# ScalarE takes over the last output tile of the linear layer, and VectorE alone checks its last weight pieces

## The edit

ScalarE's two squares and the two TensorE products on their sums go, and VectorE looks at l8 and l9 as well, in one instruction of 128 words. VectorE adds the rows of the third part ahead of this look and of the maximum; before, both narrow parts were added after it. The fourth sum is opened on TensorE with an identity product of its `x1` rows (fp32, 128x128), so it holds the residual, and ScalarE copies it to `out_t` and stores it. The threshold of the flag changes with its meaning.

```diff
--- before.py
+++ after.py
@@ -105,7 +105,6 @@
 
         EARLY_LOADS = PAIRS + 1
         STORE_PIECE = 7
-        LATE = 2
         w0_abs = sb("w0_abs", [P, D], BF16)
         w1_abs = onehot
         square = sb("square", [P, 2, 2 * PAIR * OWN], BF16)
@@ -113,7 +112,6 @@
         mean_squares = sb("mean_squares", [P, NT])
         rms = sb("rms", [P, NT])
         sumsq = sb("sumsq", [P, PAIRS // 2])
-        late_sumsq = sb("late_sumsq", [P, LATE])
         known_bad = sb("known_bad", [P, 1])
         bad = sb("bad", [P, 1])
         peak = sb("peak", [P, 3])
@@ -195,6 +193,7 @@
         squared = sem("squared")
         y_ready = sem("y_ready")
         out_ready = sem("out_ready")
+        last_ready = sem("last_ready")
         bad_ready = sem("bad_ready")
         bad_summed = sem("bad_summed")
 
@@ -373,22 +372,22 @@
                 gate_and_up(j, 0, OWN, True)
 
             for i, (first, n, c) in enumerate(WL_PARTS):
+                if c == 1 and first == 0:
+                    t, c0, c1 = Y_PARTS[-1]
+                    pe.matmul(y_ps[-1], ident[:, :], x1[:, t, c0:c1], start=True, stop=False)
                 pe.wait_ge(wl_loaded[i], 16)
                 for t in range(OT):
                     for k in range(first, first + n):
                         if t == 0 and k % PAIR == 0:
                             pe.wait_ge(acts_ready, k // PAIR + 1)
+                        opened = c * OT + t == len(Y_PARTS) - 1
                         mm = pe.matmul(y_ps[c * OT + t], acts8[:, k, t * P:(t + 1) * P], w8_linear[c][:, k, :],
-                                       start=(k == 0), stop=(k == HB - 1))
+                                       start=(k == 0 and not opened), stop=(k == HB - 1))
                     if first + n == HB:
                         mm.then_inc(y_ready, 1)
 
             pe.wait_ge(bad_ready, 1)
-            pe.matmul(ok_ps[0:1, 0:1], bad[:, 0:1], ones[:, 0:1], start=True, stop=False)
-            for i in range(LATE):
-                pe.wait_ge(squared, PAIRS // 2 + i + 1)
-                mm = pe.matmul(ok_ps[0:1, 0:1], late_sumsq[:, i:i + 1], ones[:, 0:1], start=False, stop=(i == LATE - 1))
-            mm.then_inc(bad_summed, 1)
+            pe.matmul(ok_ps[0:1, 0:1], bad[:, 0:1], ones[:, 0:1], start=True, stop=True).then_inc(bad_summed, 1)
 
         def scalar_program(act):
             A = nc.scalar
@@ -470,13 +469,10 @@
             for i in range(PAIRS // 2):
                 act.wait_ge(acts_ready, 2 * i + 2)
                 sum_squares(i, acts8[:, 2 * i * PAIR:2 * (i + 1) * PAIR, :].rearrange("p k n -> p (k n)"))
-            for i in range(LATE):
-                values, loaded = weights(f"l{len(WL_PARTS) - LATE + i}")
-                act.wait_ge(loaded, 16)
-                act.wait_ge(squared, PAIRS // 2 + i)
-                A.activation(square[:, 0, 0:values.shape[1]], values, ACT.Square, accum_out=late_sumsq[:, i:i + 1]).then_inc(squared, 1)
             t, c0, c1 = Y_PARTS[-1]
-            act.wait_ge(out_ready, len(Y_PARTS))
+            act.wait_ge(y_ready, len(Y_PARTS))
+            A.copy(out_t[:, t, c0:c1], y_ps[-1]).then_inc(last_ready, 1)
+            act.wait_ge(last_ready, 1)
             act.dma_start(T["out"][t * P:(t + 1) * P, c0:c1], out_t[:, t, c0:c1]).then_inc(stored, 16)
 
         def vector_program(dve):
@@ -645,13 +641,15 @@
                 dve.wait_ge(weights(piece)[1], 16)
             see_words(w8_linear[1][:, 0:8, :].rearrange("p k d -> p (k d)"))
             see("l7")
+            add_rows(2)
+            for piece in ("l8", "l9"):
+                dve.wait_ge(weights(piece)[1], 16)
+            see_words(w8_linear[1][:, 12:16, :].rearrange("p k d -> p (k d)"))
             step(V.tensor_reduce(big[:, :], seen[:, 0:256], AX.X, ALU.max))
             V.scalar_tensor_tensor(out=bad[:, :], in0=big[:, :], scalar=BIG_SCALE, in1=known_bad[:, :],
                                    op0=ALU.mult, op1=ALU.add).then_inc(bad_ready, 1)
-            add_rows(2)
-            add_rows(3)
             dve.wait_ge(bad_summed, 1)
-            V.tensor_scalar(bad_flag[0:1, 0:1], ok_ps[0:1, 0:1], SQUARES_MAX, 0.5, ALU.is_lt, ALU.is_lt).then_inc(flag_ready, 1)
+            V.tensor_scalar(bad_flag[0:1, 0:1], ok_ps[0:1, 0:1], 1.0, 0.5, ALU.is_lt, ALU.is_lt).then_inc(flag_ready, 1)
 
         sync_program(nc.sync)
         gpsimd_program(nc.gpsimd)
```

## The computation

```python
def layer(x, ctx, ...):
    x = x + gat(ctx, layernorm(x), W0, ..., W1, ...)     # x1 in the kernel
    xn = layernorm(x)
    gate = qdot(xn, w_gating[0])                         # qdot: both sides cast to fp8 e4m3, bf16 out
    up = qdot(xn, w_gating[1])
    return x + qdot(gelu(gate) * up, w_linear)           # hidden 2048, features 512
```

## Where the time went without the edit

| what | value |
|---|---|
| median of three runs | 56.7 us |
| profiled execution, its own time | 56.61 us |
| its span on the slowest core (4) | 55.2 us |
| spans of the eight cores | 53.4 to 55.2 us |
| PE, DVE, ACT busy | 85%, 69%, 59% |
| landing of the narrow stores after issue: SyncE's, ScalarE's (core 4) | 1.6 us, 1.7 us |
| ScalarE's Exp of 128x256 fp32 from PSUM | 383 ns |
| ScalarE's square of 128x256 fp8 (l8, l9) | 416 ns, and 187 ns to read the sum |
| weight loads of the narrow pieces wait for DMA, core 4, from 50.0 us | 0.20, 0.20 and 0.25 us |
| core 1: last L381 product ends, last look (L503) ends, flag (L654) starts | 51.54, 51.16, 52.19 us |

### One profiled run, no edit

One profiled execution on the slowest core, in us unless ns is written; L12 is line 12 of the kernel. 1 busy time (PEld: TensorE's weight loads), 2 busy tenths in 40 slices (PEclk: granted clock), 3 DMA queues, 4 the chain that ended last, 5 costly groups with the idle time before them and its releaser, 6 DMA issues.

```text
span 55.2 us, 1105 instructions; the slowest of 8 cores (53.4 to 55.2 us)
## 1 busy us (share of the span) xinstructions
PE 47.0 (85%) x391; PEld 36.6 (66%) x392; DVE 38.3 (69%) x103; ACT 32.4 (59%) x66; POOL 13.2 (24%) x33
## 2 busy tenths in 40 slices
PE   2999995989999987997919999999999686679920
PEld 2999974866756856883709999888887253237610
DVE  0700889596089199469841988999999999149970
ACT  0900827032399668025924799999999999600520
POOL 4300008998000000400049999200000000000000
DMA  0479999989999999999999999999999999992264
GB/s 0 82 220 288 277 269 322 344 145 89 85 85 90 88 88 74 83 86 93 88 85 83 93 77 74 98 72 87 86 89 80 88 85 81 85 76 15 60 228 107
DMA packets 3752, 6.41 MB, mean 116 GB/s; under 512 B 673, under 2 KB 2209, under 8 KB 3618
## 3 DMA queue, kind: packets, MB, share of 16 engines
q0 software_dynamic: 2592, 3.15, 72.2%
q1 hardware_dynamic: 1008, 3.12, 19.2%
q10 hardware_dynamic: 146, 0.07, 0.6%
HBM read 15.24 MB, written 0.52 MB: 285 GB/s over the span
## 4 chain that ended last, share of the span: by engine, by line
PE 34%; DMA 32%; DVE 18%; POOL 6%; issue 3%; ACT 3%; DVEq 0%
DMA f_w_linear<-wl 32%; PE f_bank L266 11%; PE f_bank L323 7%; PE f_bank L271 4%; PE f_bank L308 4%; PE f_bank L315 3%; POOL f_w_linear L247 3%; PE f_bank L286 3%; DVE f_x L558 2%; DVE f_x_less L555 2%; DVE f_bn L563 2%; DVE f_seen L503 2%; DVE f_xq L572 2%; POOL f_rms L258 2%; DVE f_e L632 2%
## 5 line engine op out<-in xcount | busy, mean ns | idle before, releaser
L351 PE MATMUL f_bank<-f_x_T,f_w_gating 128*128 128x256 fp8e4 (+1 forms) x160 | 14.4, 251 | 0.0
L351 PEld LDWEIGHTS f_bank<-f_x_T,f_w_gating 128*128 128x128 fp8e4 x160 | 13.0, 98 | 1.3
L381 PE MATMUL f_bank<-f_w_linear,f_acts 128*128 128x384 fp8e4 (+1 forms) x64 | 8.2, 274 | 1.9 <-DMA f_w_linear<-wl 1.8
L381 PEld LDWEIGHTS f_bank<-f_w_linear,f_acts 128*128 128x128 fp8e4 x64 | 4.6, 98 | 5.5 <-DMA f_w_linear<-wl 4.0
L323 PE MATMUL f_bank<-s_W,f_h_T 128*128 128x256 f32 x32 | 7.7, 390 | 0.0
L266 PE MATMUL f_bank<-f_idle 128*128 128x128 bf16 x66 | 6.3, 285 | 1.0 <-DVE f_idle L512 1.0
L266 PEld LDWEIGHTS f_bank<-f_idle 128*128 128x128 bf16 x66 | 6.0, 135 | 1.0 <-DVE f_idle L512 1.0
L323 PEld LDWEIGHTS f_bank<-s_W,f_h_T 128*128 128x128 f32 x32 | 5.6, 190 | 1.5 <-DVE f_h_T L548 0.5
L247 POOL DMA_DIRECT2D f_w_gating<-wg x8 | 4.6, 607 | 6.5 <-DMA s_x_t<-x 6.5
L503 DVE SCALAR_TENSOR_TENSOR f_seen<-f_w_gating,f_seen 128x512 uint32<-128x512 uint32 x8 | 5.5, 684 | 0.0
L247 POOL DMA_DIRECT2D f_w_linear<-wl x10 | 5.4, 545 | 0.0
(11 more groups left out here) (93 smaller groups left out, 58.9 us busy)
## 6 DMA issues: line engine op xcount, KB each, us to landing
f_w_gating<-wg POOLq DMA_DIRECT2D x8, 256.0 KB, 17.6
s_x_t<-x SPq DMA_DIRECT2D x2, 512.0 KB, 5.9
s_W<-W SPq DMA_DIRECT2D x1, 1024.0 KB, 11.2
f_w_linear<-wl POOLq DMA_DIRECT2D x3, 192.0 KB, 15.6
s_first<-first SPq DMA_DIRECT2D x1, 546.0 KB, 8.5
out<-f_e SPq DMA_DIRECT2D x2, 192.0 KB, 2.0
f_w_linear<-wl POOLq DMA_DIRECT2D x2, 96.0 KB, 17.4
f_w_linear<-wl POOLq DMA_DIRECT2D x3, 64.0 KB, 17.9
```

Of the source, the lines that this page charges most:

```text
L351: mm = pe.matmul(dst[j % 2][:, i * OWN + r0:i * OWN + r1], w[:, g, k, i * P:(i + 1) * P], x_T[:, k, r0:r1], start=(k == 0), stop=(k == KD ...
L381: mm = pe.matmul(y_ps[c * OT + t], acts8[:, k, t * P:(t + 1) * P], w8_linear[c][:, k, :], start=(k == 0), stop=(k == HB - 1))
```

## On the chip

The edit cost 1.8% of the run time.

The changed kernel takes 57.22 us (median of four runs, 57.05 to 57.42) against 56.74 us: ratio 1.018, 95% interval 1.012 to 1.025. It is slower; a small gain, 56.4 us, had been forecast. Measured again later it took 56.68 us against 56.28: ratio 1.012, interval 1.007 to 1.018. The sign is the same in all of them.

What follows compares the result with a forecast made beforehand. The last store's landing was taken to end the span, the flag having 0.9 us of slack. Stores 0.7 us earlier, cut to 0.4 by the flag, gave 0.3 over the slowest cores: 56.7 - 0.3 = 56.4 us, range 55.95 to 56.75.

Steps and rivals of the forecast that it cites:

- ScalarE's copy takes 0.3 us and its store goes out 0.7 us earlier: Fourth part's store chain: a 128x128 copy of about 0.3 us, store near 52.8 instead of 53.5, landing near 54.5 us.
- The addition and the look move the flag by 0.5 us: VectorE before the maximum: addition 282 ns, new look 292 ns, gaps some 0.62 us; `bad` to flag 0.28 instead of 0.38.
- Where TensorE's third sum is late, VectorE waits for it and the flag moves more: Cores where TensorE ends after the look at l7: on core 1 the flag moves 0.75 us, only 0.15 us gained.
- The opening product vanishes in the waits for the pieces: TensorE's fp32 opener of the fourth sum should be absorbed in waits of 0.20, 0.20 and 0.25 us.
- The flag has 0.9 us of slack, so 0.5 us of it are free and the end comes 0.4 us earlier: Program end: SyncE waits 0.9 us for stores after the flag; flag 0.5 us later takes over, gain 0.4 instead of 0.7.
- The stores, 0.7 us earlier, free the end: Last landings: fourth part near 54.5 us, 0.7 us earlier, third about 54.4; the old landing ended the span at 55.2.
- a late third sum: Strongest slower case: opener not absorbed, third sum 0.4 us late, flag over 0.9 us later, slack spent, time 56.9 us.

Runs made afterwards that it cites:

- the store part alone: Kernel before plus fourth sum opened with residual rows on TensorE, copied and stored by ScalarE, VectorE's fourth addition dropped, flag unmoved; 56.33 against 56.52 us, ratio 1.001.

## Looking back

### Why the prediction was wrong

The main cause: the change makes the flag later, and the end of the program counts from the flag. On six of the eight cores the flag starts 0.43 us later after the looks at the narrow pieces (2.20 us against 1.77), over all eight 0.6 us later after the last weight packet. The time less the longest of the eight spans, the rest, rose from 1.43 to 1.88 us, and that rest plus the mean span, which scatters less than the time, by 0.55 us. With nothing done to the kernel before but the flag delayed by 0.6 us, the rest rose to 1.95 us and rest plus mean span by 0.57 us; with the flag delayed by 1.2 us the latter rose by 1.06 us, and the time by 2.3% (57.51 against 56.28 us). In the profiled executions of the kernel before, the changed one and five variants, the time is 3.05 to 3.16 us after the start of the latest flag of any core in all but one; the exception, 3.40 us, is the variant that leaves out the looks and has its flag ahead of both last stores.

Point by point:

- *ScalarE's copy takes 0.3 us and its store goes out 0.7 us earlier.* Right. The copy took 0.27 us; the store was issued at 52.88 us, 1.10 us after the start of the looks against 1.82 before.
- *The addition and the look move the flag by 0.5 us.* Right in its terms: 0.29 us and 0.28 us, and from the end of `bad` to the flag 0.28 us instead of 0.38, as forecast. On the six cores where VectorE did not wait it came to 0.43 us.
- *Where TensorE's third sum is late, VectorE waits for it and the flag moves more.* Right: VectorE waited 0.43 and 0.73 us there on cores 0 and 4, and their flags started 2.59 and 2.90 us after the looks began. They were not the slowest cores.
- *The opening product vanishes in the waits for the pieces.* Held: it took 0.38 us of TensorE, a wait of 0.23 us for a piece stood behind it as before, and with opener, copy and early store alone the kernel took 56.33 against 56.52 us, ratio 1.001.
- *The flag has 0.9 us of slack, so 0.5 us of it are free and the end comes 0.4 us earlier.* This step failed. The 0.9 us was SyncE's wait for the stores, that is the slack of one engine on its way to its last instruction. The others load the flag too, branch, and then the queues fetch instructions, from 1.6 us after the start of the flag's load (1.59 to 1.62 us, means of eight cores, in both kernels and in both with the flag delayed). Before, this ran beside the landing of the last stores and began at the end of the record; the later flag pushed it past the end. With the flag 0.6 us late SyncE still waited 0.4 us for the stores, and the time had risen all the same. The slack was about 0.1 us: the time came 3.16 us after the latest flag in the kernel before and 3.05 to 3.12 us after it in the changed kernel and with the flag delayed.
- *The stores, 0.7 us earlier, free the end.* They bought nothing that can be measured: with the store part alone, which sends the last store 0.2 us earlier, rest plus mean span was 0.09 us more (standard error 0.09 us), and the ratio's interval 0.995 to 1.008.
- *Net 0.3 us faster, range 55.95 to 56.75, slower by over 1% with a chance of 7%.* The measured 57.22 us lies above the range. The term of the sum for the slack, 0.9 us, should have been near nought; then the flag's 0.43 to 0.5 us stand as the loss, and 56.74 + 0.5 gives 57.2, near the 57.22 us that were measured. The forecast named the flag's slack as its weak place, but had it spent only by a late third sum.

Reading only the span would have hidden this: the profiled span was 55.1 us after and 55.2 before, while the profiled executions took 57.05 and 56.61 us. The sign was there beforehand in one number, the 1.4 us between span and time: something runs behind the last instruction, and no wait in the record says what starts it.

The Trainium skill, in "Runtime: NRT & Kernel Launch", section "The ~15µs preamble/postamble breakdown", says that behind the kernel stands a barrier that waits until all engines are done. That agrees with the dependence of the rest on the flag, which every engine awaits (1.43 us before, 1.95 us with the flag alone 0.6 us later), and not on SyncE alone; the barrier itself is in no trace here. The same page of the Trainium skill, section "Instruction fetch mechanics", says that a taken branch to a page that isn't loaded forces a DMA fetch of it before execution goes on. The traces have packets of the instruction queues 1.6 us after the flag's load starts, before and after the change, and 1.8 us after it without the looks; that the end waits for them, no run shows.

What stays open: whether the end waits for the fetch of these instructions, for the slowest engine's branch (TensorE's took 0.39 us on the slowest core, the others' 0.06 to 0.08), or for something that the record doesn't hold. The runs fix when it starts, not what it is. Open too is why the kernel without looks gained 0.42 us for a flag 0.6 us earlier: the landing of its last stores or ScalarE, which issues one of them and then loads the flag, may end last there. A late store with the flag unmoved would tell; there is no such run.

### What to carry to other kernels

Slack read from one engine's last wait is that engine's slack: where all engines wait for a flag and branch, ask when each of them gets there and what follows for it, and hold the time of the execution against the span before and after. When the time less the span changes with an edit, look at what releases the engines' last instructions. Work that was moved ahead of the flag cost nearly its full length here, though another chain appeared to end later: with the third addition kept behind the maximum, rest plus mean span rose by 0.24 us instead of 0.55.

### What the runs showed of the hardware

Behind the flag the engines' load of one word from SBUF took 463 to 549 ns each in the changed kernel (before, VectorE's 614), and the branch on it 64 to 84 ns on four engines but 393 ns on TensorE, so that in the changed kernel TensorE's branch is the last instruction of the span on every core. Lines of two views, each of one source line (median in the middle, ns), core 2 of the changed kernel:

```profile
L1007 SPq TENSOR_LOAD <-s_bad_flag x1: 463/463/463, 54.2 to 54.2; - x1
L1007 DVEq TENSOR_LOAD <-s_bad_flag x1: 549/549/549, 54.2 to 54.2; - x1
L1010 SPq COMPARE_BRANCH  x1: 64/64/64, 54.7 to 54.7; - x1
L1010 PEldq COMPARE_BRANCH  x1: 393/393/393, 54.7 to 54.7; - x1
```

The time less the longest span held within 0.13 us over 17 runs of the kernel before, while the time itself spread over 0.8 us: for questions about a kernel's last microsecond it is the sharper gauge. It also moves when another instruction becomes the last of the span, so the mean span belongs beside it.
